# Two-row bias matmuls padded to 128 rows, and 95 matmuls into an unread bank, in an attention and mixture-of-experts kernel

## The edit

`ones_row`, `b3_parts` and `br_parts` grow from 2 to 128 partitions. Rows 2 to 127 of all three are zero: GpSimd clears `b3_parts`, VectorE clears `br_parts` and fills a new `two_ones` with zeros and then two rows of ones, from which ScalarE makes `ones_row`. The sums are the same. SyncE waits for the clearing before it loads b3's parts. `keep_busy` now writes bank 4, and nineteen more of its matmuls stand in each of steps -1 to 3: 4 before `weigh_tokens`, 3 before `mix_channels`, 3 before `spread_br` and `attend`, 6 before `transpose_xn` and 3 before `project_kv`.

```diff
@@ -117,7 +117,7 @@
         b3_lo = sb("b3_lo", [E, F], F32R)
-        b3_parts = sb("b3_parts", [2, E, F], F32R)
+        b3_parts = sb("b3_parts", [P, E, F], F32R)
         eps = sb("eps", [P, 2, TPU])
@@ -131,8 +131,9 @@
         br_first = sb("br_first", [2, CE])
-        br_parts = sb("br_parts", [2, CE], F32R)
-        ones_row = sb("ones_row", [2, P], F32R)
+        br_parts = sb("br_parts", [P, CE], F32R)
+        two_ones = sb("two_ones", [P, P])
+        ones_row = sb("ones_row", [P, P], F32R)
         wq_t = sb("wq_t", [DIM, C])
@@ -453,6 +454,7 @@
+            sp.wait_ge(pool_steps, 2)
             for part, done, half in ((b3_hi, b3_hi_ready, 0), (b3_lo, b3_lo_ready, 1)):
@@ -579,7 +581,7 @@
                     nc.tensor.matmul(bank[2 + m][:, 0:2 * CE].rearrange("p (s c) -> p s c", s=2), ones_row[:],
-                                     br_parts[:].unsqueeze(1).broadcast_to([2, 2, CE]), start=True, stop=False)
+                                     br_parts[:].unsqueeze(1).broadcast_to([P, 2, CE]), start=True, stop=False)
@@ -624,7 +626,7 @@
-            def keep_busy(n, o=bank[7]):
+            def keep_busy(n, o=bank[4]):
@@ -719,6 +721,7 @@
                 later, new, old = i.shift(2), i.shift(1), i.shift(-1)
+                warm_up = -1 <= i.n < FIRST_STEP
                 turn(slot_of_turn(i, 0))
@@ -729,6 +732,8 @@
                         load_experts(p)
+                if warm_up:
+                    keep_busy(4)
                 turn(slot_of_turn(i, 1))
@@ -736,9 +741,13 @@
                     mean_of_wg()
+                if warm_up:
+                    keep_busy(3)
                 turn(slot_of_turn(i, 2))
                     mix_channels(i)
+                if warm_up:
+                    keep_busy(3)
                 turn(slot_of_turn(i, 3))
@@ -751,9 +760,13 @@
                         count_rows(p)
+                if warm_up:
+                    keep_busy(6)
                 turn(slot_of_turn(i, 5))
                     transpose_xn(later)
+                if warm_up:
+                    keep_busy(3)
                 turn(slot_of_turn(i, 6))
@@ -801,8 +814,8 @@
                 act.wait_ge(wr_logits_sb, 2)
-                act.wait_ge(dve_consts, 2)
-                nc.scalar.activation(ones_row[:], all_ones[0:2, :], ACT.Copy)
+                act.wait_ge(dve_consts, 3)
+                nc.scalar.activation(ones_row[:], two_ones[:], ACT.Copy)
                 nc.scalar.activation(br_hi[:], br_row[:], ACT.Copy).then_inc(br_hi_ready, 1)
@@ -979,6 +992,8 @@
             nc.vector.memset(seen[:], 0.0)
+            nc.vector.memset(two_ones[:], 0.0)
+            nc.vector.memset(br_parts[:].bitcast(F32), 0.0)
             nc.vector.memset(done_rows[:], 0.0)
@@ -988,6 +1003,7 @@
             dve.wait_ge(dve_consts, 2)
+            nc.vector.memset(two_ones[0:2, :], 1.0).then_inc(dve_consts, 1)
             nc.vector.tensor_tensor(up_to[:], iota_e[0:1, :].unsqueeze(1).broadcast_to([1, E, E]),
@@ -1046,7 +1062,7 @@
                       br_steps, 1)
-                nc.vector.scalar_tensor_tensor(out=br_parts[:], in0=br_lo[:].bitcast(F32), scalar=ident[0:2, 1:2],
+                nc.vector.scalar_tensor_tensor(out=br_parts[0:2, :], in0=br_lo[:].bitcast(F32), scalar=ident[0:2, 1:2],
                                                in1=br_first[:], op0=ALU.mult, op1=ALU.add).then_inc(br_ready, 1)
@@ -1357,6 +1373,7 @@
                            channel_multiplier=1).then_inc(pool_consts, 1)
+            nc.gpsimd.memset(b3_parts[:].bitcast(F32), 0.0).then_inc(pool_steps, 1)
```

## What the kernel has to compute

```python
def attention(x):                       # added to x; ln = layer norm over channels
    q, k, v = ln(x) @ Wq + bq, ln(x) @ Wk + bk, ln(x) @ Wv + bv    # 64 each
    desc = einsum('bnd,bnv->bvd', q, softmax(k, axis=positions))
    out  = einsum('bvd,bnv->bnd', desc, softmax(v, axis=positions))
    return out @ Wr + br

def experts(t):                         # added to t; 8 experts, 2 per token, F = 384
    w = softmax(top_2(t @ Wg))
    h, g = t @ W1[e], t @ W3[e] + b3[e]
    return sum(w * ((silu(h) * g) @ W2[e]) for the two e)

x = x + attention(x)
x = x + experts(ln(x))
```

## Where the time went without the edit

| | |
|---|---|
| median of three executions | 328.57 us |
| the profiled execution | 331.15 us |
| its span, first to last instruction | 329.4 us |
| TensorE matmuls (PE) | 279.9 us busy, 85% |
| TensorE weight loads (PEld) | 223.3 us, 68% |
| VectorE (DVE) | 197.2 us, 60% |
| ScalarE (ACT) | 149.5 us, 45% |
| GpSimd (POOL) | 134.7 us, 41% |

### One profiled run, no edit

One profiled execution on the slowest core, in us unless ns is written; L12 is line 12 of the kernel. 1 busy time (PEld: TensorE's weight loads), 2 busy tenths in 40 slices (PEclk: granted clock), 3 DMA queues, 4 the chain that ended last, 5 costly groups with the idle time before them and its releaser, 6 DMA issues.

```text
span 329.4 us, 6564 instructions
## 1 busy us (share of the span) xinstructions
PE 279.9 (85%) x1593; PEld 223.3 (68%) x1593; DVE 197.2 (60%) x809; ACT 149.5 (45%) x406; POOL 134.7 (41%) x150
## 2 busy tenths in 40 slices
PE   3869889885799999899989878999999999999400
PEld 1538657663587887688878766878888888888300
DVE  4445878977168476855946766674455554444733
ACT  2375385672453783384364337333333333333100
POOL 4000045755056157526735732775333333333600
PEclk9999999999999999999999979999999999999955
DMA  4798001111232011222211122232311111018068
GB/s 113 243 330 219 4 25 41 43 37 52 50 92 81 8 35 48 74 76 74 65 34 33 58 72 74 77 97 82 83 49 50 50 50 48 27 29 276 24 219 298
DMA packets 32247, 28.35 MB, mean 86 GB/s; under 512 B 5658, under 2 KB 30052, under 8 KB 32212
## 3 DMA queue, kind: packets, MB, share of 16 engines
q1 hardware_dynamic: 25120, 16.85, 18.6%
q0 software_dynamic: 4320, 8.92, 8.2%
q10 hardware_dynamic: 2772, 2.17, 2.0%
HBM read 15.89 MB, written 12.01 MB: 85 GB/s over the span
## 4 chain that ended last, share of the span: by engine, by line
PE 60%; DVE 11%; ACT 7%; issue 7%; DMA 5%; POOL 3%; SPq 1%; DVEq 0%; POOLq 0%; ACTq 0%
PE bank L672 12%; PE bank L662 8%; PE bank L643 6%; PE bank L645 6%; PE bank L644 6%; PE bank L647 6%; DMA both<-result_rows 3%; PE bank L561 3%; PE bank L589 3%; PE bank L638 2%; PE bank L598 2%; POOL sorted_rows L1366 2%; PE bank L571 2%; PE bank L544 2%; ACT L919 2%
## 5 line engine op out<-in xcount | busy, mean ns | idle before, releaser
L1373 POOL DMA_INDIRECT result_rows<-ys,xs x71 | 69.2, 974 | 91.5 <-ACT ys L897 74.4
L1366 POOL DMA_INDIRECT sorted_rows<-row_buf,position x64 | 61.9, 967 | 85.4 <-ACT row_buf L854 45.9
L897 ACT ACTIVATE ys<-bank,xs 128x128 f32<-128x128 f32 x71 | 26.0, 367 | 98.8 <-PE bank L672 98.7
L672 PE MATMUL bank<-w_down,act_t 128*128 x426 | 60.3, 278 | 3.4 <-ACT ys L897 3.4
L672 PEld LDWEIGHTS bank<-w_down,act_t 128*128 128x128 f32 x426 | 53.8, 194 | 4.6 <-issue 4.6
L643 PE MATMUL bank<-w_up,xs_hi 128*128 x142 | 55.2, 389 | 0.0
L1245 DVE TENSOR_TENSOR act_rows<-both,bank 128x384 f32<-128x384 f32 x71 | 39.2, 552 | 26.1 <-PE bank L647 24.5
L1238 DVE TENSOR_TENSOR xs_lo<-bank,xs_hi 128x128 fp32r<-128x128 f32 x71 | 20.6, 290 | 54.7 <-ACT xs_hi L885 54.6
L644 PE MATMUL bank<-w_up,xs_lo 128*128 x142 | 48.9, 345 | 0.0
L645 PE MATMUL bank<-w_up,xs_hi 128*128 x142 | 48.8, 344 | 0.0
L662 PE MATMUL bank<-ident,act_rows 128*128 128x128 f32 x213 | 38.5, 290 | 5.7 <-DVE act_t L1251 5.4
(11 more groups left out here) (156 smaller groups left out, 363.3 us busy)
## 6 DMA issues: line engine op xcount, KB each, us to landing
xs<-sorted_rows SPq DMA_DIRECT2D x71, 65.0 KB, 1.9
both<-result_rows SPq DMA_DIRECT2D x16, 256.0 KB, 4.3
x_all<-x_dram SPq DMA_DIRECT2D x8, 256.0 KB, 3.4
out_dram<-both ACTq DMA_DIRECT2D x8, 256.0 KB, 4.2
both<-L_ffn_W_dram SPq DMA_DIRECT2D x2, 960.0 KB, 8.2
w_down<-L_ffn_W_dram SPq DMA_DIRECT2D x3, 512.0 KB, 10.1
both<-L_ffn_W_dram SPq DMA_DIRECT2D x2, 576.0 KB, 5.4
result_rows<-ys,xs POOLq DMA_INDIRECT x71, 2.3
```

Of the source, the lines that this page charges most:

```text
L672: last = nc.tensor.matmul(bank[4][:, 0:C], act_t[s.par][:, k * P:(k + 1) * P], w_down[:, ds(e, 1), k * C:(k + 1) * C].rearrange("p a c -> ...
L1366: nc.gpsimd.indirect_dma_start(out=sorted_rows.ap(), out_offset=bass.IndirectOffsetOnAxis(ap=position[u.par][:, c:c + 1], axis=0), in_=row ...
L1373: nc.gpsimd.indirect_dma_start(out=result_rows.ap(), out_offset=bass.IndirectOffsetOnAxis(ap=xs[s.ring][:].bitcast(I32)[:, DEST:DEST + 1], ...
```

## A guess before measuring

TensorE was taken to bound the late expert turns alone, with holes around each two-row matmul. Terms -9.9 - 6.4 - 1.0 + 0.1 = -17.2 us, off the median 328.57, gave 311.4 us; its own range 307.5 to 315, overall 305.5 to 318.

## On the chip

The kernel now needs 4.6% less time.

The changed kernel took 313.85 us (median of four, 312.51 to 315.19), the kernel before 328.92 beside it (four, 328.45 to 330.33): a ratio of 0.9535 with a 95% interval of 0.9482 to 0.9588, 15.1 us less. The forecast was 311.4, from 17.2 us less. Some executions of a kernel run slower as a whole; medians and ranges in this document are of all executions, ratios of the faster ones alone, and the profiled execution before, 331.15 us, was one of the slower.

A forecast was written before the change was run, and what follows sets the result against it.

The forecast's parts named there:

- Padding, late turns: From 212 us on, a 128-row b3 matmul loses both holes: 0.29 us per turn, 34 turns, 9.9 us; bounds zero to 0.29.
- Padding, the other turns: The 36 turns among attention steps: 22 counted at 0.29, 6.4 us less; bounds 0 and 10.4.
- Fillers, steps -1 and 0: New matmuls of ones there: clock rises at about 22 us, mix of step 0 comes 0.5 us late (-1.5 to +5).
- Fillers, steps 1 to 3: New matmuls of ones there: at full clock VectorE bounds the steps, and two waits of 0.77 go, 1.5 us gained.
- rival 4: Clock doesn't rise in steps -1 to 3, so the matmuls of ones cost 23 us: 335 us in all; chance 0.04.
- What costs nothing: GpSimd's clearing of b3_parts, 2.7 us, is hidden; of VectorE's three extra memsets one may add 0.1 us.
- The first turns: After the scatter of step 3 TensorE idles, the clock falls and must rise again as before: no gain.
- rival 1: Clock stays up across 76 to 85 us, so the first turns save 3.5 us more: 308 us; chance 0.14.
- The median and the profiled execution: Profiled execution lies 2.6 us above the median 328.57, a good part by the clock fall; terms taken off the median.

The follow-up runs named there:

- fill_only: The 19 matmuls of ones in each of steps -1 to 3 put into the kernel before, without padding; 328.3 us, ratio 0.9939.
- change_again: The unaltered changed kernel, run once more on another chip; 314.38 us, ratio 0.9566 to the kernel before.
- dve_clear_again: Repeat on another chip of the changed kernel with b3_parts cleared by VectorE instead of GpSimd; 314.97 us, ratio 0.9579.
- warm_ranks: The changed kernel with b3_parts cleared by VectorE and 6 more matmuls of ones before each rank of steps 1 to 3; 311.35 us, ratio 0.945.
- dve_clear: The changed kernel with b3_parts cleared by VectorE ahead of its other constants instead of by GpSimd; 313.14 us, ratio 0.9552.
- pad_dve: The changed kernel without the matmuls of ones in steps -1 to 3, b3_parts cleared by VectorE; 313.71 us, ratio 0.9537.
- keep_warm: The changed kernel with VectorE's clearing and more matmuls of ones before the ranks of steps 1 to 4 and behind step 4's logits; 309.73 us, ratio 0.9433.

## Review

### Why the prediction was right, and where it was off

**Padding, late turns: right, a little small.** 34 x 0.29 = 9.9 was forecast and 10.5 measured over 35 turns. The turn shrank by 0.34: besides the 0.29, the transposes that follow start the next product 0.32 us after them (226.96, 227.28) where it was 0.38. Not every one of the 35 intervals gave that, for three of them hold waits or other gaps (3.00, 3.25 and 2.85 us). What the upper bound of the term supposed, that both holes belong to the row count, is now shown, by 64 rows against 96.

**The rule against it** (the Trainium skill, "TensorE: Matmul & The Clock Gate", LDWEIGHTS: the load costs by columns) holds for the load, 0.19 us with 96 and with 128 rows, but says nothing of when a load may start; by it alone the change would have given 1 us. The rule for it (the Trainium skill, "TensorEngine Tiling (Array Packing)", Key Properties: a change of tiling mode drains the engine) agrees with the trace at 2, 64, 96 and 128 rows, if 2 and 64 rows count as another mode and 96 do not.

**Padding, the other turns: too large.** "22 x 0.29 = 6.4" was 5.5 as measured and 3.9 with before's clock fall taken out: some 13 turns' worth, not 22. The holes in the middle grew, 1.19 to 1.68 and 1.91 to 2.14, 0.25 to 0.63 in step 5, and new ones came up (0.42 at 155.57): between the 2nd and the 36th b3 matmul TensorE is idle 7.5 us before and 12.0 after. I had allowed two turns for new waits. Whether the fall is to be taken out is less sure than I thought: `fill_only` has it too, and `change_again`, `dve_clear_again` and `warm_ranks` of the eleven profiles with 96 or 128 rows, which then take 113.6 to 114.5 us for this stage in place of 112.1 to 112.5. Like against like, fall against fall, 117.8 became 114.4 in `change_again`, 3.4 us.

**Fillers, steps -1 and 0: right.** The clock rose at about 21.6 (22 was taken), L546 started at 24.85 (25.3), mix at 30.36 (30.6). In part this is luck: the start was 2.2 us later than I thought, but the clock, up for a while behind the starting matmuls, gave back 1.6 of that before the new ones began (the logits of step -1 at 15.79, against 15.18 before).

**Fillers, steps 1 to 3: wrong in the sign.** The step "So these steps gain 2 x 0.77 = 1.5 us" took the clock as up from 22 us on. It fell twice, and in the first of these falls the matmuls of ones at 0.43 us and the slow L563 and L573 made VectorE wait for TensorE: rival 4's mechanism, in parts of steps 1 and 3 in place of whole steps. Step 1 is 1.7 us longer than before and step 3 0.9, step 2 1.4 shorter. VectorE as the bound of a step at full clock was right: 11.6 and 12.3 us with the holes filled.

**What costs nothing: wrong.** "2.7 us, behind GpSimd's other constants, with nothing to do until its first scatter" had the length right (2.65) and priced the clearing by what waits for it. It blocked another engine: 2.2 us at the start. Of these, 1.3 are still there at the first row transpose.

**The first turns: a gain that I had put at zero,** 2.24 us. It looks like rival 1 and isn't: the clock did not stay up (L640 takes 0.45 at 86.06), it rose sooner. Padding itself takes some 0.4 us (at 1.2 GHz the first b3 matmul starts 0.32 after its predecessor in `dve_clear` in place of 0.45, and its successor 0.45 after it in place of 0.62; before the second it is 0.13 again), the rest is the earlier rise of the clock. From first row transpose to second b3 matmul it is 8.15 us in both kernels with two rows, and 5.9 to 7.1 in the padded ones without matmuls in step 4; with 64 rows, which keep the hole, it is 6.6 in the one profile there is, so the hole is not all of it. Why the clock rises earlier there was not tried on its own and stays open.

**The median and the profiled execution.** I put a good part of the 2.6 us between them to the clock fall. No run shows that: `fill_only`'s profiled execution has the same fall (six L672 pieces take 1.42 us) and lies at its kernel's median, 328.32 against 328.3.

So the total came out well partly by luck: the middle was overrated by 0.9 us, or by 2.5 without the fall, and the start had the wrong sign, 2.2 us off, while the first turns gave 2.2 that I had at zero and the late turns 0.6 more. The reading that decides, padding brings nearly everything and the matmuls of ones next to nothing, is borne out: 0.9537 with padding alone, 0.9939 with those alone, some 2 us where I had forecast 1.0.

### What to carry to other kernels

Look at the loads, not at the matmuls: a weight load that starts only with its own matmul is the sign, and here a matmul of 2 or 64 rows between full ones paid for it twice, before itself and behind; with 96 or 128 rows, zeros included, it started as close to its neighbours as they to each other. Filling idle stretches with matmuls brought 0.6% here until it covered the holes before the ranks or those of step 4; whether it keeps the clock up must be read from durations. A constant that is cleared "in idle time" can stop another engine: look what runs beside it. And before a few microseconds near the start are put down to an edit, look at two executions of one kernel: here they lay 3.7 us apart.

### What was not expected of the hardware

- A memset on GpSimd held up copies on VectorE: four casts of 0.15 to 0.18 us lasted 2.42 to 2.59, until the 2.65 us memset ended. VectorE's own memsets ran beside GpSimd's clearing of pad_rows undisturbed (0.17 us each between 1.02 and 1.67). The Trainium skill, "SBUF — State Buffer", two separate sides, says that VectorE and GpSimd share a pair of ports by an exclusive lock, which VectorE needs for some kinds of instruction; the trace agrees as to casts and memsets. Which port mode the casts use is not shown by any run here.
- The clock row isn't to be trusted when it reads 1.00 for a stretch: before, 37.8 to 76.4 us reads 1.00 with L544 at 2.08 us, and `pad_dve` reads 0.50 there with L546 at 2.07. Durations of equal instructions tell the level.
- The clock fell in the changed kernel behind a wait of 1.23 us that was followed by matmuls of few columns (8 to 32), in a step whose TensorE was otherwise busy nearly throughout. With six matmuls of ones in that hole it did not. The length of the wait alone doesn't tell: behind 1.27 us in step 2 of the same execution, and behind 1.03 in step 1 of `fill_only`, it stayed up.
- The ten starting matmuls of ones raised the clock in some executions and not in others: L511 behind them takes 0.27 us in `dve_clear` and 0.42 in `keep_warm`, whose code is the same up to there.
